# Token blocks: one half of the scaled narrowing weights written by ScalarE instead of GpSimd

**Trace summary.** One profiled execution on the slowest core, in us unless ns is written; L12 is line 12 of the kernel. 1 busy time (PEld: TensorE's weight loads), 2 busy tenths in 40 slices (PEclk: granted clock), 3 DMA queues, 4 the chain that ended last, 5 costly groups with the idle time before them and its releaser, 6 DMA issues. The chain is left out here.

```text
span 1760.4 us, 21965 instructions
## 1 busy us (share of the span) xinstructions
PE 1353.8 (77%) x7148; PEld 973.3 (55%) x7148; DVE 1070.3 (61%) x2344; ACT 757.6 (43%) x1509; POOL 889.9 (51%) x685
## 2 busy tenths in 40 slices
PE   3599999999579984865898964777783069999993
PEld 2366666666434443544566644677672047777762
DVE  4789999995369965988233323888986113323331
ACT  1267777776367752325332323354443024333430
POOL 6756666665312220000588860005365727777877
PEclk9889999999778886986899996998895579999997
DMA  7821111111001126900454531011121135554422
GB/s 65 63 57 49 50 52 50 39 49 49 1 0 52 57 60 113 184 9 17 100 100 83 100 46 48 13 49 60 49 68 52 56 86 82 84 85 71 71 44 25
DMA packets 178463, 105.09 MB, mean 60 GB/s; under 512 B 50853, under 2 KB 166850, under 8 KB 178370
## 3 DMA queue, kind: packets, MB, share of 16 engines
q1 hardware_dynamic: 137922, 74.17, 17.1%
q0 software_dynamic: 40448, 29.78, 14.1%
HBM read 58.60 MB, written 48.12 MB: 61 GB/s over the span
## 5 line engine op out<-in xcount | busy, mean ns | idle before, releaser
L2317 POOL DMA_INDIRECT out_dram<-mo_yo,mo_ids x160 | 250.1, 1563 | 93.9 <-issue 53.9
L256 DVE SCALAR_TENSOR_TENSOR cnx_y<-top_hT,tok_cw,cnx_y 128x1012 f32<-128x1012 f32 (+2 forms) x192 | 252.0, 1352 | 4.9
L1836 POOL DMA_INDIRECT table<-att_rows,att_sloti x128 | 128.6, 1005 | 221.6 <-DVE att_rows L2049 183.4
L2332 ACT ACTIVATE mo_hs<-mo_psh,mo_b 128x512 f32<-128x512 f32 x160 | 110.0, 687 | 187.2 <-PE mo_psh L2384 187.2
L2384 PE MATMUL mo_psh<-mo_xT,mo_w 128*128 128x512 f32 x320 | 146.8, 602 | 8.8 <-DVE mo_gw L2341 3.6
L2395 PE MATMUL mo_pso<-mo_w,mo_hs 128*128 128x128 f32 x1280 | 149.6, 275 | 1.2 <-DVE mo_yo L2352 1.2
L1466 POOL DMA_INDIRECT moe_xg<-xrows,top_idx x64 | 62.0, 968 | 174.7 <-POOLq L42 151.4
L2395 PEld LDWEIGHTS mo_pso<-mo_w,mo_hs 128*128 128x128 f32 x1280 | 146.2, 192 | 1.9 <-DVE mo_yo L2352 1.4
L480 PE MATMUL cnx_psout<-cnx_gl,cnx_w2s 128*128 128x256 f32 x512 | 138.9, 398 | 5.2 <-POOL cnx_w2s L420 3.4
L2348 DVE TENSOR_TENSOR mo_yo<-mo_pso,mo_b 128x512 f32<-128x512 f32 x40 | 27.7, 692 | 185.0 <-DMA out_dram<-mo_yo,mo_ids 154.8
L403 POOL TENSOR_TENSOR cnx_g<-cnx_ss,top_half 128x8 f32<-128x8 f32 x32 | 74.5, 2327 | 125.5 <-ACT cnx_junk L370 125.5
(11 more groups left out here) (399 smaller groups left out, 2975.3 us busy)
## 6 DMA issues: line engine op xcount, KB each, us to landing
cnx_inv<-inv SPq DMA_DIRECT2D x32, 512.0 KB, 3.7
table<-sel_empty SPq DMA_DIRECT2D x8, 1370.0 KB, 21.9
mo_xg<-table SPq DMA_DIRECT2D x40, 274.0 KB, 3.0
moe_w<-L_ffn_w_dram SPq DMA_DIRECT2D x32, 256.0 KB
ybuf<-lru_ho SPq DMA_DIRECT2D x8, 512.0 KB, 3.2
xrows<-lru_x SPq DMA_DIRECT2D x8, 512.0 KB, 3.3
att_h<-ybuf SPq DMA_DIRECT2D x8, 512.0 KB, 5.2
out_dram<-att_h SPq DMA_DIRECT2D x8, 512.0 KB, 3.1
```

The source lines that it names most:

```text
L256: last = dve.scalar_tensor_tensor(dst[:, :, a:b], src[:, :, a + o:b + o], w["cw"][:, n // NU, t:t + 1], dst[:, :, a:b], ALU.mult, ALU.add)
L1836: pool.indirect_dma_start(table, bass.IndirectOffsetOnAxis(ap=sloti[:, m % 2, q, t:t + 1], axis=0), rows_out[:, m % 2, t, :], None).then_i ...
L2317: pool.indirect_dma_start(out, bass.IndirectOffsetOnAxis(ap=ids[:, i, t:t + 1], axis=0), yo[:, p.u, t, :], None, bounds_check=T - 1, oob_i ...
L2332: act.activation(hs[:, p.u, m, :], psh[:, m, :], ACT.Gelu, bias=b1[:, p.e, m:m + 1])\
```

**Timings so far.**

- median of 3 runs: 1772.33 us (1762.74 to 1774.31)
- profiled execution, its own time: 1762.12 us
- its span: 1760.4 us
- mean granted TensorE clock: 0.892
- busy in the span: PE, DVE, ACT, POOL: 1353.8, 1070.3, 757.6, 889.9 us
- token stage, 280 to 320 us, busy of 40 us: PE, DVE, ACT, POOL: 38.85, 38.48, 29.32, 25.97 us
- granted clock in that stretch: 1.00

**Reference program.**

```python
def _grn(x, w, b):
    g = jnp.sqrt(jnp.sum(x * x, axis=1, keepdims=True))      # over the tokens of a sequence
    norm = g / (jnp.mean(g, axis=-1, keepdims=True) + 1e-06)
    return w * (x * norm) + b + x

def _block(x, cw, cb, lg, lb, W1, B1, gw, gb, W2, B2):
    identity = x
    h = jnp.transpose(x, (0, 2, 1))
    h = jax.lax.conv_general_dilated(h, cw, window_strides=(1,), padding=[(3, 3)], feature_group_count=C, ...)
    h = h + cb[None, :, None]
    h = jnp.transpose(h, (0, 2, 1))
    h = _layernorm(h, lg, lb)
    h = jnp.einsum('btc,cd->btd', h, W1) + B1
    h = jax.nn.gelu(h, approximate=False)
    h = _grn(h, gw, gb)
    h = jnp.einsum('btd,dc->btc', h, W2) + B2
    return identity + h
```

**Change tried.** ACT gets a function `scaled` at the head of its step: four activations (Identity, scale from a column of `gs`) write the half `h = 1` of `w2s`, one for each sequence. GpSimd keeps the half `h = 0`, in one multiply. A semaphore `w2b` counts ACT's half. PE waits for both before the narrowing matmuls; DVE waits for both before it writes `gs` again.

```diff
@@ DVE, scales(n)
                     if n >= 2:
                         dve.wait_ge(S["w2s"], n - 1)
+                        dve.wait_ge(S["w2b"], n - 1)
@@ ACT
+            def scaled(n):
+                if there(n):
+                    act.wait_ge(S["sc"], n + 1)
+                    if n >= 2:
+                        act.wait_ge(S["w2"], n - 1)
+                    for b in range(UB):
+                        last = act.activation(w2s[:, n % 2, 1, b, :], w["w2"][:, n // NU, 1, :], ACT.Identity,
+                                              scale=gs[:, n % 2, 1, b:b + 1])
+                    last.then_inc(S["w2b"], 1)
+
             def step(n):
+                scaled(n - 6)
                 hidden(n - 4, 0, "w0", "gelu0")
                 variances(n - 2)
                 mean_plus(n - 5)
@@ GpSimd, scaled(n)
-                    for h in range(2):
-                        last = pool.tensor_tensor(w2s[:, n % 2, h, :, :], bc(w["w2"][:, n // NU, h, :], 1, UB),
-                                                  bc(gs[:, n % 2, h, :], 2, C), ALU.mult)
-                    last.then_inc(S["w2s"], 1)
+                    pool.tensor_tensor(w2s[:, n % 2, 0, :, :], bc(w["w2"][:, n // NU, 0, :], 1, UB),
+                                       bc(gs[:, n % 2, 0, :], 2, C), ALU.mult).then_inc(S["w2s"], 1)
@@ PE, narrow_and_variances(n, v)
                 if there(n):
                     pe.wait_ge(S["w2s"], n + 1)
+                    pe.wait_ge(S["w2b"], n + 1)
```

More of the change, by code:

```diff
@@ L210, in token_blocks @@
         S = {n: s.sem(n) for n in ("ps", "hT", "mid", "conv", "cent", "sq", "stat", "stc", "rs", "norm", "w0", "w1",
-                                   "gelu0", "gelu1", "ss", "g", "gm", "gme", "sc", "w2s", "w2", "res")}
+                                   "gelu0", "gelu1", "ss", "g", "gm", "gme", "sc", "w2s", "w2b", "w2", "res")}
         s_ids, s_pos, s_idf, s_tr, s_idx = s.sem("idin"), s.sem("posin"), s.sem("idf"), s.sem("tr"), s.sem("idx")
```

**Predicted.** The token stage was taken as bound by the loop of narrowing, widening, centring on PE and squares on ACT, delayed by ACT's queue. 1768 + 147 (delay) + 35 (clock) = 1950 us, range 1905 to 2005.

**After the run.** The edit cost 14.6% of the run time.

The changed kernel takes 2028.41 us (median of 4 runs, 2026.58 to 2031.49) against 1772.55 us before (4 runs), a ratio of 1.146 with a 95% interval of 1.142 to 1.150. That is slower, as forecast, but above the forecast range, which ended at 2005 us.

The account below looks back on a forecast made before the run.

Parts of the forecast that it names:

- That the narrowing would be put off by the squares and the copies: Token stage: PE's narrowing waits for ACT's eight squares and four copies, first matmul from 306.87 to about 311.6 us.
- What this delay costs: Token-stage loop: 4.75 us more in each of 31 steps where copies and narrowing meet, 147 us.
- the estimated 1.5: ACT's four copies at the head of its step: 0.38 us each, 1.5 us for four.
- The clock, forecast at 35 us with 78 us as the most: PE idle over 4 us of every 16: 2.5 us a step if its clock always falls, 78 us; 35 taken.
- The mean clock of 0.66 from 100 to 110 us: Sign from the earlier trace: granted clock averaged 0.66 in a stretch with a PE gap like the expected one.
- That GpSimd's shorter work, one multiply in place of two, gives nothing: Token stage, GpSimd's half: its result was ready before the narrowing started, so one multiply fewer gains nothing.
- The rival that would have left 1768 us: ACT's squares overlap the wait, copies come early, shorter GpSimd work frees the DVE-bound loop; within 1%: 0.02, faster: 0.01.

**Why the prediction had the direction right and the size too small.**

The main cause of the measured outcome is the place of ACT's copies in its program, not their cost: 250 of the 265 us went when the copies alone were moved. In the changed kernel they stand behind eight squares with sums; PE's narrowing, which the squares of the centred values used to release, must wait for all of that and then for the copies; and while it waits, PE's clock falls. With the same four copies put ahead of the eight squares, the kernel took 1778.4 us, against 2028.4 us behind them and 1763.4 us before the change. With no copies on ACT at all, but the release kept behind the squares (with a drain of ACT, so that it didn't overtake them), it took 1947.0 us. Of the 9.1 us that each step lost, the wait in ACT's queue is 3.87 us and PE's lower clock 5.23 us.

Point by point:

- That the narrowing would be put off by the squares and the copies: right. The first narrowing matmul came 6.01 us behind the start of the squares of the centred values, where it had come after 1.52 us: 4.49 us later, with 4.75 forecast.
- What this delay costs, forecast at 4.75 us in 31 steps, 147 us: too large. With the clock held at the upper level by four unused matmuls in the gap, a step took 15.25 us against 11.38 before the change, 3.87 us more. The stage as a whole shifted by 261.0 us, which is 28.7 times the 9.1 us that a step of the changed kernel (20.48 us) is longer than one before, and 28.7 x 3.87 = 111 us. Two things were missed. The copies took 1.26 us for four, not the estimated 1.5. And before the change PE waited after the narrowing for GpSimd's norms; with the narrowing late these are ready, which gives back 0.48 us in every step (5.67 us from the first narrowing matmul to the widening, 6.15 before). In the kernel before, whose narrowing began at 306.87 us, that wait and the widening are these lines:

```profile
312.55 0.61 PE L497 MATMUL cnx_psgm<-cnx_g,top_half_mean 128*128 128x4 f32 x4 [0.38 <-POOL cnx_g L403]
...
313.02 1.96 PE L463 MATMUL cnx_psw<-cnx_yn,tok_w 128*128 128x512 f32 x4
```

- The clock, forecast at 35 us with 78 us as the most: this is the step that failed. Two readings of the changed kernel give its price. A step took 20.48 us, and 15.25 us with the clock held up, 5.23 us less; and the time in which PE worked at the lower level was 10.3 us a step in the mean, half of which is 5.2 us. Over 28.7 steps 5.23 us are 150 us, more than the wait in ACT's queue. (That 111 and 150 us add up to the shift of 261 us follows from how 28.7 was reckoned. The gain of 133 us from unused matmuls in only 25 steps, 5.3 us in each, is the independent check.)
- Why it was too small: the forecast took some 5 us of matmul work in each step at the lower level and counted half of it, 2.5 us, as lost. At half the clock 5 us of work take 10, so 5 us are lost: the narrowing took 10.2 us instead of 5.2. With the clock low in each of 31 steps that would have been 155 us and not 78. And the forecast took less than half of even its own most, as if the clock would often hold; it fell in every steady step, as none was shorter than 18.57 us, against 15.25 with the clock held up. In the mean the granted clock was 0.71 from 118 to 579 us, where it had been 1.00 from 113 to 420 us.
- How long the clock stays low wasn't priced either. In one step of 22.85 us it was low from 302.3 to 319.4 us, through the narrowing, the means, the widening and part of the centring; in the next two, of 20.01 and 18.58 us, it rose before the narrowing had ended.
- The trace of before already held this sign, and it was read loosely. The mean clock of 0.66 from 100 to 110 us was taken as that of a stretch with such a gap, of over 4 us; the gap there is 2.75 us, and after it the clock was at the lower level from 102.5 to 109.3 us, with four passes of 128x512 matmuls taking 2.90 us in place of 1.88:

```profile
104.70 1.01 PE L497 MATMUL cnx_psgm<-cnx_g,top_half_mean 128*128 128x4 f32 x4 [2.75 <-POOL cnx_g L403]
...
107.31 2.90 PE L463 MATMUL cnx_psw<-cnx_yn,tok_w 128*128 128x512 f32 x4
```

- The Trainium skill, "TensorE: Matmul & The Clock Gate", section "HAM oscillation — how this bites in real kernels", tells of a loop whose wait lets the clock fall in each round. The traces agree: the steps of the changed kernel at 304 and 327 us began their narrowing at the lower level, and four unused matmuls in the wait took that away (clock 1.00 from 120 to 400 us, 1895.4 us for the kernel).
- That GpSimd's shorter work, one multiply in place of two, gives nothing: right for the time, but not because nothing changed. Its one multiply took 1.68 us in the step at 296 us, not half of the 2.58 us of the two. And DVE's six taps (its multiply-adds of the convolution) went from 8.13 to 7.53 us a step. DVE then waited for the slower loop, so none of it reached the end.
- The rival that would have left 1768 us, ACT making its copies early enough: did not happen. The squares of the centred values wait for PE's centring of the same step, so ACT could not get ahead of PE; the copies ended 5.76 us behind the start of those squares.

**What to carry to other kernels.**

In a loop where two engines release each other in turn, the place of an instruction in its engine's program can cost far more than the instruction: here 1.26 us of copies cost 0.56 us a step ahead of the eight squares with sums and 9.1 us behind them. When a change opens an idle gap on PE in every step, price the clock too: look up in the trace how long PE stayed slow after a gap of that size, count all the matmul work that falls in it, and take the whole of its duration at full clock as lost, since it takes twice as long. Work handed to an engine that is idle for a quarter of the time (ACT was busy for 29.32 of 40 us) isn't free if it stands behind work that its reader doesn't need.

**What the runs showed of the hardware that was not expected.**

- The clock can stay low while PE is busy without a break. From 304.2 to 314.4 us of the changed kernel PE was busy for 10.20 of 10.20 us, with 128x256 and 128x1 matmuls, and the granted clock was 0.50; it rose only at about 319.4 us, among 128x512 matmuls. In the next two steps, with the same instructions, it rose at 336.5 and 353.5 us, within the narrowing itself. So the kind of matmul alone doesn't decide it; why the low stretches last 17.1, 10.2 and 6.8 us by turns stays open.
- Idle times of PE of 1.7 to 2.0 us before the narrowing went with a mean clock of 0.95, of 3.2 us with 0.78, and of 4.33 us with 0.71. The mean hides that the same idle time, 1.7 us, was followed by a fall in one step and not in the next.
- A semaphore raised by ACT's queue overtook two squares of 0.40 us each that stood ahead of it in the program; with a drain it came 4.88 us behind the start of the squares of the centred values instead of 3.67.
- GpSimd and DVE slow each other. Before the change the slowest tap of DVE took 1859 ns with a median of 1274; with one GpSimd multiply fewer the slowest was 1282. It was 1282 in each of the four kernels traced in which GpSimd writes one half, and 1859 to 1865 in each of the four in which it writes both. GpSimd's power of 128x8 behind ACT's sums went from a median of 2478 to 1682 ns with DVE idle for more of each step, though its own work was the same. The taps (minimum, median, maximum in ns, first the kernel before, then the changed one):

```profile
L256 DVE SCALAR_TENSOR_TENSOR cnx_y<-top_hT,tok_cw,cnx_y x192: 1261/1274/1859, 46.3 to 411.5; 128x1012 f32<-128x1012 f32 x64, 128x1016 f32<-128x1016 f32 x64, 128x1020 f32<-128x1020 f32 x64
```

```profile
L256 DVE SCALAR_TENSOR_TENSOR cnx_y<-top_hT,tok_cw,cnx_y x192: 1260/1273/1282, 46.4 to 650.8; 128x1012 f32<-128x1012 f32 x64, 128x1016 f32<-128x1016 f32 x64, 128x1020 f32<-128x1020 f32 x64
```

In one step of the kernel before, the tap of 1.86 us began at 294.0 us, while GpSimd's two multiplies ran from 292.25 to 294.82 us. The Trainium skill, "SBUF — State Buffer", section "Who interferes with whom", says that the two engines share one pair of ports as an exclusive lock, so that the later one waits. The tap agrees: 294.82 us plus its usual 1.27 us is 296.1 us, a little past its measured end at 295.9 us. Not every instruction pair behaved so: GpSimd's power of 128x8 ran from 298.64 to 301.12 us, and the taps that began beside it at 299.7 and 300.9 us took at most 1282 ns.
